# Rounding feed-forward weights to eight-bit values: GpSimd's part moved to ScalarE and VectorE, two pieces interleaved

## The chip, the cores and the metric

One core of one Trainium2 chip runs the whole program. The metric is the device time in microseconds (us) of one execution; the median of several executions is given. A profiled execution adds a trace with a start and a duration for every instruction.

## The reference

Two decoder layers work on x of shape (8, 256, 512), that is 2048 tokens of 512 values. Each layer adds a cross-attention and then a feed-forward part, both behind a layer norm. The change lies in the feed-forward part of the first layer, whose weights are rounded to eight-bit floating point before they are used:

```python
def _quantized_matmul(x, w, scale):
    wq = w.astype(jnp.float8_e4m3fn).astype(x.dtype)
    y = jnp.einsum('bsi,io->bso', x, wq)
    return y * scale
gate = jax.nn.silu(_quantized_matmul(x, gate_w, gate_scale))
up = _quantized_matmul(x, up_w, up_scale)
fuse = gate * up
return _quantized_matmul(fuse, down_w, down_scale)
```

gate_w and up_w are 512 x 1536, down_w is 1536 x 512. The rounding keeps three bits behind the leading one and the sign, with a smallest step for small values.

## The kernel before

The stages follow one another, with a barrier of all engines between two of them: load, layer norm, attention of the first layer, layer norm, feed-forward of the first layer (`ffn_stage`, the stage of this case), layer norm, attention of the second layer, layer norm, a mixture of experts.

`ffn_stage` cuts the 1536 hidden columns into NF = 12 blocks `f` of 128 and the 2048 tokens into NG = 4 groups of 512. The first group is written out as straight code; the other three run the same body in a loop. In the first group the weights of each block are also loaded and rounded, and stay in SBUF (tile `ffn_w`) for the other groups. "Step f" is block f of the first group.

The weights of a block are 128 rows of 1536 values, in two pieces of 768 (`c` = 0 and 1). Piece 0 holds the gate weights and half of the up weights, piece 1 the other half and the down weights. There is one buffer `raw[c]`, one `magic[c]` and one `raised[c]` for each piece. The rounding goes in four operations on 128x768 values:

- L1084, VectorE: keep the exponent bits of raw (a power of two), into magic
- L1087, VectorE: magic = max(magic, 2^-6) x 1.5 x 2^20
- L1089, VectorE: raised = raw + magic, which pushes the low bits out
- L1060, GpSimd: w = raised - magic, the rounded weight

SyncE loads the next block into `raw[c]` (L990 and L991 for piece 0, L994 and L995 for piece 1) as soon as L1089 has read it (`magic_made`).

The other work of a step: TensorE does 8 matmuls for gate and 8 for up (L1166, each weight against a high and a low part of the normalised tokens), and 8 for down of the step before (L1151). ScalarE makes `silu` of the gate (L1135). VectorE multiplies it with up into `fuse` (L1114). ScalarE rounds that to the matmul's own format, `fz_hi` (L1137), and GpSimd takes the rest, `fz_lo` (L1067), which the down matmuls need too. Each engine has its instructions in program order and waits on semaphores. On VectorE the rounding of block f + 1 stands ahead of `fuse` of block f; on GpSimd it stands ahead of `fz_lo` of block f.

The lines that set this order on VectorE:

```python
def body(i, add):
    for f in range(NF):
        if i is None and f + 1 < NF:
            round_up(f + 1)
```

Of the kernel before, what the change touches and what calls it, by code (L numbers as in the profile page):

```python
# [12 lines left out]
ALU = mybir.AluOpType  # L13
ACT = mybir.ActivationFunctionType
# [224 lines left out]
def attention_start(k, st, name, Wq, Wk, Wv, rms):  # L239


    nc = k.nc
    a = Parts()
    a.nkv = HB if rms else 1
    a.kvw = nkv_w = a.nkv * HD

    def sb(n, shape, dt=F32):
        return st.enter_context(nc.sbuf_tensor(f"{name}_{n}", shape, dt))

    def pair(n, shape):  # L250
        return [sb(f"{n}_hi", shape, F32R), sb(f"{n}_lo", shape, F32R)]

    a.wq, a.wkv = pair("wq", [P, KD, HB * HD]), pair("wkv", [P, KC, 2 * nkv_w])
    a.raw_a = sb("raw_a", [P, KD * HB * HD])
    a.raw_b = sb("raw_b", [P, KC, 2 * nkv_w])
    a.ctxT = sb("ctxT", [P, 2, KC, GT], F32R)
    a.wq_of = [[w[:, :, HD * h:HD * (h + 1)] for w in a.wq] for h in range(HB)]
    a.raw_wq_of = [a.raw_a[:, :].rearrange("p (k n) -> p k n", k=KD)[:, :, HD * h:HD * (h + 1)] for h in range(HB)]
    a.wkv_flat = [w[:, :, :].rearrange("p k n -> p (k n)") for w in a.wkv]
    a.raw_b_flat = a.raw_b[:, :, :].rearrange("p k n -> p (k n)")  # L260
    a.wq_in, a.wkv_in, a.ctx_in, a.w_hi, a.wq_split, a.wkv_split = (
        k.sem(f"{name}_{n}") for n in ("wq_in", "wkv_in", "ctx_in", "w_hi", "wq_split", "wkv_split"))
    wq_v = Wq.rearrange("(k p) n -> p k n", p=P)
    wk_v = Wk.rearrange("(k p) n -> p k n", p=P)
    wv_v = Wv.rearrange("(k p) n -> p k n", p=P)

    def load_wq(sp, hg):
        sp.dma_start(a.raw_a[:, :].rearrange("p (k n) -> p k n", k=KD), wq_v[:, :, bass.ds(hg * (HB * HD), HB * HD)]).then_inc(a.wq_in, 16)

    def load_wkv(sp, hg):  # L270
        at = bass.ds(hg * nkv_w, nkv_w)
        sp.dma_start(a.raw_b[:, :, 0:nkv_w], wk_v[:, :, at]).then_inc(a.wkv_in, 16)
        sp.dma_start(a.raw_b[:, :, nkv_w:2 * nkv_w], wv_v[:, :, at]).then_inc(a.wkv_in, 16)

    def load_ctx(sp, m):
        sp.dma_start(a.ctxT[:, :, :, :].rearrange("p a k t -> p (a k t)").bitcast(F32), k.ctx_split[m % NG]).then_inc(a.ctx_in, 16)

    def weights_hi(act, w, raw, *waits):

        for w_sem, level in waits:  # L280
            act.wait_ge(w_sem, level)
        nc.scalar.copy(w[0], raw).then_inc(a.w_hi, 1)

    def weights_lo(pool, w, raw, level, done):

        pool.wait_ge(a.w_hi, level)
        nc.gpsimd.tensor_tensor(w[1], raw, w[0].bitcast(F32), ALU.subtract).then_inc(done, 1)

    def sync(sp):
        load_wkv(sp, 0)  # L290
        load_wq(sp, 0)
        sp.wait_ge(k.ctx_stored, 16 * NG)
        load_ctx(sp, 0)

    def scalar(act):
        weights_hi(act, a.wkv_flat, a.raw_b_flat, (a.wkv_in, 32))
        for h in range(HB):
            weights_hi(act, a.wq_of[h], a.raw_wq_of[h], (a.wq_in, 16))

    def gpsimd(pool):  # L300
        weights_lo(pool, a.wkv_flat, a.raw_b_flat, 1, a.wkv_split)
        for h in range(HB):
            weights_lo(pool, a.wq_of[h], a.raw_wq_of[h], h + 2, a.wq_split)

    a.load_wq, a.load_wkv, a.load_ctx, a.weights_hi, a.weights_lo = load_wq, load_wkv, load_ctx, weights_hi, weights_lo
    a.sync, a.scalar, a.gpsimd = sync, scalar, gpsimd
    return a


def attention_stage(k, name, start, Wo, mask=None, gq=None, gk=None):  # L310
# [17 lines left out]
    with ExitStack() as st:  # L328
# [4 lines left out]
            return [sb(f"{n}_hi", shape, F32R), sb(f"{n}_lo", shape, F32R)]  # L333

        def sem(n):
            return k.sem(f"{name}_{n}")

        wo = pair("wo", [P, HB, D])
        qT = [pair(f"qT{h}", [P, GT]) for h in range(HB)]
# [669 lines left out]
def ffn_stage(k, start):  # L1009

    nc, banks = k.nc, k.banks
    half = 3 * D // 2
    raw, scale_rows, dsc, raw_in, scales_in = start.raw, start.scale_rows, start.dsc, start.raw_in, start.scales_in
    b_gate, b_up, b_y = banks[0:2], banks[2:4], banks[4:8]
    with ExitStack() as st:
# [3 lines left out]
        def sem(n):  # L1019
            return k.sem(f"ffn_{n}")  # L1020
# [8 lines left out]
        ysc = [r[:, 0:D] for r in raised]  # L1029
        block = st.enter_context(nc.Block())  # L1030
        scales_turned, scales_ready = sem("scales_turned"), sem("scales_ready")
        magic_chain, magic_made, w_ready = (sem(n) for n in ("magic_chain", "magic_made", "w_ready"))
        gate_made, up_made, silu_done, fuse_done, fz_hi, fz_split, y_made, y_chain, y_added = (
            sem(n) for n in ("gate_made", "up_made", "silu_done", "fuse_done", "fz_hi", "fz_split", "y_made", "y_chain", "y_added"))

        @block.sync
        def _(sp):
            with sp.Fori(0, NF - 1) as f:
                steps = start.load(sp, f + 1)
                for c in range(2):  # L1040
                    sp.wait_ge(magic_made, f * 2 + (c + 1))
                    next(steps)

        def groups(eng, body):

# [7 lines left out]

        @block.gpsimd
        def _(pool):
            def round_off(f):

                for c in range(2):
                    pool.wait_ge(magic_made, 2 * f + c + 1)
                    nc.gpsimd.tensor_tensor(w[:, f, half * c:half * (c + 1)], raised[c][:, :], magic[c][:, :], ALU.subtract).then_inc(w_ready, 1)  # L1060

            def body(i, add):
                for f in range(NF):
                    if i is None and f + 1 < NF:
                        round_off(f + 1)
                    pool.wait_ge(fz_hi, level(i, add, NF, f + 1))
                    nc.gpsimd.tensor_tensor(fz[f % 2][1][:, :], fuse[f % 2][:, :], fz[f % 2][0][:, :].bitcast(F32),  # L1067
                                            ALU.subtract).then_inc(fz_split, 1)

            round_off(0)  # L1070
            groups(pool, body)

        stats_chain = k.ln_sems[0]
# [1 line left out]
        @block.vector  # L1075
        def _(dve):

            def round_up(f):

                for c in range(2):  # L1080
                    dve.wait_ge(raw_in[c], 32 * (f + 1))
                    if f >= 1:
                        dve.wait_ge(w_ready, 2 * (f - 1) + c + 1)
                    nc.vector.tensor_scalar(magic[c][:, :].bitcast(U32), raw[c][:, :].bitcast(U32), 0x7F800000, None,  # L1084
                                            ALU.bitwise_and).then_inc(magic_chain, 1)
                    dve.wait_ge(magic_chain, 4 * f + 2 * c + 1)
                    nc.vector.tensor_scalar(magic[c][:, :], magic[c][:, :], 2.0 ** -6, 1.5 * 2.0 ** 20, ALU.max, ALU.mult).then_inc(magic_chain, 1)  # L1087
                    dve.wait_ge(magic_chain, 4 * f + 2 * c + 2)
                    nc.vector.tensor_tensor(raised[c][:, :], raw[c][:, :], magic[c][:, :], ALU.add).then_inc(magic_made, 1)  # L1089

            def add_y(i, add):

# [15 lines left out]
            def body(i, add):  # L1108
                for f in range(NF):
                    if i is None and f + 1 < NF:  # L1110
                        round_up(f + 1)
                    dve.wait_ge(up_made, level(i, add, NF, f + 1))
                    dve.wait_ge(silu_done, level(i, add, NF, f + 1))
                    nc.vector.scalar_tensor_tensor(fuse[f % 2][:, :], b_up[f % 2][:, :], scales[:, NF + f:NF + f + 1], silu[f % 2][:, :],  # L1114
                                                   ALU.mult, ALU.mult).then_inc(fuse_done, 1)
                    if i is not None and f == 0:
                        add_y(i, add - 1)
                    if i is not None and f == 2:
                        statistics(i, add - 1)

            round_up(0)
            dve.wait_ge(scales_turned, 1)
            nc.vector.tensor_copy(scales[:, :], b_gate[0][:, 0:2 * NF]).then_inc(scales_ready, 1)
            groups(dve, body)
# [4 lines left out]

        @block.scalar  # L1130
        def _(act):
            def body(i, add):
                for f in range(NF):
                    act.wait_ge(gate_made, level(i, add, NF, f + 1))
                    nc.scalar.activation(silu[f % 2][:, :], b_gate[f % 2][:, :], ACT.Silu, scale=scales[:, f:f + 1]).then_inc(silu_done, 1)  # L1135
                    act.wait_ge(fuse_done, level(i, add, NF, f + 1))
                    nc.scalar.copy(fz[f % 2][0][:, :], fuse[f % 2][:, :]).then_inc(fz_hi, 1)  # L1137

            act.wait_ge(scales_ready, 1)
            groups(act, body)  # L1140

# [557 lines left out]
def decoder_layers(nc, x, ctx_1024, mask, w0, f0, w1, m1, out):  # L1699
    with ExitStack() as st:  # L1700
        k = Parts()
        k.nc = nc
        k.sem = lambda n: st.enter_context(nc.semaphore(n))
        k.banks = [st.enter_context(nc.psum_tensor(f"bank{i}", [P, 512], F32)) for i in range(8)]
        k.x_sb = st.enter_context(nc.sbuf_tensor("x_sb", [P, NT, D], F32))
        k.xnT_hi = st.enter_context(nc.sbuf_tensor("xnT_hi", [P, KD, T], F32R))
# [52 lines left out]
```

## Time and profile before

| | us |
|---|---|
| median of 3 runs | 2400.26 (2398.65 to 2401.52) |
| the profiled execution, its own time | 2404.99 |
| its span in the trace | 2402.8 |
| first matmul of the feed-forward stage to the end of the first group's rounding | 806 to 902 |
| the other three groups | 902 to 1107 |

A duration read from the trace belongs to the execution of 2404.99 us. Times are counted from the start of the span. PE is TensorE's matmuls, PEld its weight loads, DVE is VectorE, ACT is ScalarE, POOL is GpSimd, SPq is the queue of SyncE that issues transfers. An engine counts as busy while an instruction of its own is under way, also where that instruction is held up after it has started.

### The profile page before, as it was taken

The numbers are of one execution on the slowest core, as the hardware profiler recorded it, in microseconds if no ns is written. First come the engines' busy times: TensorE is split into PE (matmuls) and PEld (weight loads), VectorE is DVE, ScalarE is ACT, GpSimd is POOL, SyncE is SP. The second block draws the span as 40 slices with busy tenths as digits, with TensorE's granted clock in tenths as the row PEclk, the third lists the DMA queues.
The fourth block names the chain that finished last, engine by engine and source line by source line (L and its number), as shares of the span: only waits on it lengthen the run. The fifth ranks groups of instructions, "written<-read, shape, count | busy, mean of one in ns | idle before, by whom it ended". The sixth has DMA issues, their size and how long they took to land. (4 is left out here: it accounts for less than half of the span.)

```text
span 2402.8 us, 38656 instructions
## 1 busy us (share of the span) xinstructions
PE 2179.4 (91%) x12367; PEld 1888.2 (79%) x12367; DVE 1595.1 (66%) x3802; ACT 1208.3 (50%) x3284; POOL 594.5 (25%) x1194
## 2 busy tenths in 40 slices
PE   4999999999997679996999999999999998479993
PEld 4898998898886457775788888888888887268882
DVE  5777777777777992225466666666666666667776
ACT  3445555455553312223566666666666664247772
POOL 1010000000000462222333323343333321025441
PEclk8999999999999899998899999999999998779997
DMA  6112112121110220001112111111112110258886
GB/s 240 50 61 74 61 49 74 61 74 48 61 62 1 81 82 1 0 0 35 53 45 73 58 44 52 47 66 44 52 44 74 49 36 1 74 213 290 289 277 260
DMA packets 74346, 195.51 MB, mean 81 GB/s; under 512 B 8432, under 2 KB 39176, under 8 KB 61472
## 3 DMA queue, kind: packets, MB, share of 16 engines
q1 hardware_dynamic: 64416, 173.60, 20.5%
q0 software_dynamic: 7680, 16.80, 2.1%
q10 hardware_dynamic: 2176, 4.19, 0.5%
q8 instruction: 37, 0.61, 0.1%
q14 instruction: 37, 0.30, 0.0%
HBM read 177.78 MB, written 25.17 MB: 84 GB/s over the span
## 5 line engine op out<-in xcount | busy, mean ns | idle before, releaser
L502 PE MATMUL bank<-l_wkv_hi,l_ctxT 128*128 128x256 f32 (+1 forms) x1024 | 280.4, 346 | 9.5 <-PEq L135 9.0
L791 DVE TENSOR_TENSOR l_v_lo<-bank,l_v_hi 128x128 fp32r<-128x128 f32 (+1 forms) x256 | 91.6, 358 | 223.4 <-ACT l_v_hi L688 222.1
L791 DVE TENSOR_TENSOR l_pT_lo<-bank,l_pT_hi 128x512 fp32r<-128x512 f32 x256 | 175.1, 684 | 81.7 <-ACT l_pT_hi L713 81.7
L502 PE MATMUL bank<-l_wo_hi,l_oT_hi 128*128 128x512 f32 x528 | 217.7, 412 | 2.8 <-DVE l_oT_lo L791 2.8
L707 ACT ACTIVATE l_probs<-l_scored,l_nbias 128x256 f32<-128x256 f32 x256 | 128.2, 501 | 166.6 <-DVE l_nbias L844 163.2
L502 PE MATMUL bank<-xnT_hi,l_wq_hi 128*128 128x512 f32 x512 | 210.4, 411 | 0.0
L502 PE MATMUL bank<-l_wo_lo,l_oT_hi 128*128 128x512 f32 x528 | 209.2, 396 | 0.0
L502 PEld LDWEIGHTS bank<-l_wkv_hi,l_ctxT 128*128 128x128 f32 x1024 | 184.3, 194 | 30.9 <-issue 9.4
L502 PE MATMUL bank<-l_wo_hi,l_oT_lo 128*128 128x512 f32 x528 | 208.3, 394 | 0.0
L502 PE MATMUL bank<-xnT_hi,l_wq_lo 128*128 128x512 f32 x512 | 203.3, 397 | 0.0
L502 PE MATMUL bank<-xnT_lo,l_wq_hi 128*128 128x512 f32 x512 | 202.5, 395 | 0.0
L713 ACT CAST l_pT_hi<-bank 128x512 fp32r<-128x512 f32 x256 | 150.7, 589 | 75.4 <-PE bank L569 75.4
L707 ACT ACTIVATE l_probs<-bank,l_nbias,l_rr 128x256 f32<-128x256 f32 x256 | 142.7, 565 | 86.1 <-DVE l_nbias L834 86.1
L1166 PE MATMUL bank<-xnT_hi,ffn_w 128*128 (+1 forms) x384 | 156.1, 406 | 29.9 <-POOL ffn_w L1060 24.3
L873 DVE TENSOR_TENSOR x_sb<-bank,x_sb 128x512 f32<-128x512 f32 x264 | 175.5, 680 | 3.5 <-PE bank L502 3.3
L502 PE MATMUL bank<-l_wkv_lo,l_ctxT 128*128 128x256 f32 (+1 forms) x512 | 175.0, 342 | 0.0
L859 DVE TENSOR_SCALAR l_probs<-l_probs,l_rden 128x256 f32<-128x256 f32 x512 | 166.5, 368 | 9.0
L502 PE MATMUL bank<-l_pT_hi,l_v_hi 128*128 128x256 f32 x520 | 154.5, 297 | 13.1 <-DVE l_pT_lo L791 13.1
L569 PE MATMUL bank<-ident,l_probs 128*128 128x128 f32 x1024 | 156.0, 275 | 5.9 <-DVE l_probs L859 5.9
L1166 PE MATMUL bank<-xnT_lo,ffn_w 128*128 (+1 forms) x384 | 152.0, 396 | 0.0
L791 DVE TENSOR_TENSOR l_qT_lo<-bank,l_qT_hi 128x512 fp32r<-128x512 f32 x128 | 87.9, 687 | 95.0 <-ACT l_q L676 79.0
L502 PE MATMUL bank<-l_kT_hi,l_qT_hi 128*128 128x256 f32 x512 | 147.6, 288 | 2.9 <-DVE l_kT_lo L791 2.2
(254 smaller groups left out, 5973.0 us busy)
## 6 DMA issues: line engine op xcount, KB each, us to landing
l_ctxT<-ctx_split SPq DMA_DIRECT2D x64, 1024.0 KB, 4.8
moe_raw_gu<-in_L_ffn_gate_up_proj SPq DMA_DIRECT2D x32, 1024.0 KB
moe_raw_dn<-in_L_ffn_down_proj SPq DMA_DIRECT2D x32, 512.0 KB
l_raw_a<-in_L_xattn_Wq SPq DMA_DIRECT2D x16, 512.0 KB, 5.7
l_raw_a<-in_L_xattn_Wo SPq DMA_DIRECT2D x16, 512.0 KB, 5.3
x_sb<-in_x SPq DMA_DIRECT2D x4, 1024.0 KB, 11.4
ctx_split<-ct SPq DMA_DIRECT2D x4, 1024.0 KB, 11.1
xn_rows<-xn SPq DMA_DIRECT2D x16, 256.0 KB, 2.4
```

Source lines behind the costliest of these rows:

```text
L502: mm = nc.tensor.matmul(out, a[x], b[y], start=(i == 0), stop=(i == n - 1))
L569: mm = nc.tensor.transpose(b_pt[:, S * s + P * t:S * s + P * (t + 1)], probs[u % 2][:, t, P * s:P * (s + 1)], k.ident[:, :])
L707: ins = nc.scalar.activation(probs[u % 2][:, t, :], src, ACT.Exp, bias=nbias[:, i:i + 1], scale=scale, accum_out=rsum[:, i:i + 1])
L713: nc.scalar.copy(pT[0][:, :, :].rearrange("p s q -> p (s q)"), b_pt[:, :]).then_inc(pT_hi, 1)
L791: nc.vector.tensor_tensor(pair[1], src, pair[0].bitcast(F32), ALU.subtract).then_inc(done, 1)
L859: ins = nc.vector.tensor_scalar(row, row, rden[:, 2 * u + t:2 * u + t + 1], None, ALU.mult)
L873: nc.vector.tensor_tensor(row, b_q[t % 2][:, :], row, ALU.add).then_inc(y_added, 1)
L1166: mm = nc.tensor.matmul(out[f % 2][:, :], w[:, f, first + P * c:first + P * (c + 1)], part[:, c, at], start=(c == 0 and part is k.xnT_hi), ...
```

## The change

The rounding is written anew in four operations with the same values as result:

- L1134 of the changed kernel, ScalarE: magic = raw x 2^20
- L1076, VectorE: keep magic's exponent bits and set the top mantissa bit (1.5 times a power of two)
- L1080, VectorE: raised = max(magic, 1.5 x 2^14) - raw
- L1084, VectorE: w = max(magic, 1.5 x 2^14) - raised

GpSimd has no part in it any more. VectorE does each operation for both pieces before it goes to the next one. SyncE loads the next block into `raw[c]` when L1080 has read it (`raised_made`). ScalarE's scaling waits for the transfer (`raw_in`) and for the rounding of the block before to be through with magic (`w_ready`). Besides, the two attention stages now share one set of semaphores, which SyncE clears at the end of its work in the feed-forward stage.

```diff
@@ attention_start, attention_stage
-        k.sem(f"{name}_{n}") for n in ("wq_in", "wkv_in", "ctx_in", "w_hi", "wq_split", "wkv_split"))
+        k.layer_sem(n) for n in ("wq_in", "wkv_in", "ctx_in", "w_hi", "wq_split", "wkv_split"))
@@ ffn_stage
+    MAGIC_FLOOR = 1.5 * 2.0 ** 14
@@ SyncE
                 for c in range(2):
-                    sp.wait_ge(magic_made, f * 2 + (c + 1))
+                    sp.wait_ge(raised_made, f * 2 + (c + 1))
                     next(steps)
+            for s in k.layer_sems.values():
+                sp.sem_clear(s)
@@ GpSimd
-            def round_off(f):
-
-                for c in range(2):
-                    pool.wait_ge(magic_made, 2 * f + c + 1)
-                    nc.gpsimd.tensor_tensor(w[:, f, half * c:half * (c + 1)], raised[c][:, :], magic[c][:, :], ALU.subtract).then_inc(w_ready, 1)
-
             def body(i, add):
                 for f in range(NF):
-                    if i is None and f + 1 < NF:
-                        round_off(f + 1)
                     pool.wait_ge(fz_hi, level(i, add, NF, f + 1))
@@ VectorE
-            def round_up(f):
+            def round_off(f):
 
                 for c in range(2):
-                    dve.wait_ge(raw_in[c], 32 * (f + 1))
-                    if f >= 1:
-                        dve.wait_ge(w_ready, 2 * (f - 1) + c + 1)
-                    nc.vector.tensor_scalar(magic[c][:, :].bitcast(U32), raw[c][:, :].bitcast(U32), 0x7F800000, None,
-                                            ALU.bitwise_and).then_inc(magic_chain, 1)
-                    dve.wait_ge(magic_chain, 4 * f + 2 * c + 1)
-                    nc.vector.tensor_scalar(magic[c][:, :], magic[c][:, :], 2.0 ** -6, 1.5 * 2.0 ** 20, ALU.max, ALU.mult).then_inc(magic_chain, 1)
-                    dve.wait_ge(magic_chain, 4 * f + 2 * c + 2)
-                    nc.vector.tensor_tensor(raised[c][:, :], raw[c][:, :], magic[c][:, :], ALU.add).then_inc(magic_made, 1)
+                    dve.wait_ge(scaled, 2 * f + c + 1)
+                    nc.vector.tensor_scalar(magic[c][:, :].bitcast(U32), magic[c][:, :].bitcast(U32), 0x7F800000, 0x00400000,
+                                            ALU.bitwise_and, ALU.bitwise_or).then_inc(magic_made, 1)
+                for c in range(2):
+                    dve.wait_ge(magic_made, 2 * f + c + 1)
+                    nc.vector.scalar_tensor_tensor(raised[c][:, :], magic[c][:, :], MAGIC_FLOOR, raw[c][:, :],
+                                                   ALU.max, ALU.subtract).then_inc(raised_made, 1)
+                for c in range(2):
+                    dve.wait_ge(raised_made, 2 * f + c + 1)
+                    nc.vector.scalar_tensor_tensor(w[:, f, half * c:half * (c + 1)], magic[c][:, :], MAGIC_FLOOR, raised[c][:, :],
+                                                   ALU.max, ALU.subtract).then_inc(w_ready, 1)
@@ ScalarE
+            def scale_up(f):
+
+                for c in range(2):
+                    act.wait_ge(raw_in[c], 32 * (f + 1))
+                    if f >= 1:
+                        act.wait_ge(w_ready, 2 * (f - 1) + c + 1)
+                    nc.scalar.activation(magic[c][:, :], raw[c][:, :], ACT.Copy, scale=2.0 ** 20).then_inc(scaled, 1)
+
             def body(i, add):
                 for f in range(NF):
+                    if i is None and f + 1 < NF:
+                        scale_up(f + 1)
                     act.wait_ge(gate_made, level(i, add, NF, f + 1))
...
+            scale_up(0)
             act.wait_ge(scales_ready, 1)
             groups(act, body)
```

ScalarE's instructions at the start of the stage were, before:

```order
L1130 UNCONDITIONAL_BRANCH
L1135 ACT_TABLE_LOAD
L1135 ACTIVATE ffn_silu<-bank,ffn_scales 128x512
L1137 CAST ffn_fz_hi<-ffn_fuse 128x512
L1135 ACTIVATE ffn_silu<-bank,ffn_scales 128x512
L1137 CAST ffn_fz_hi<-ffn_fuse 128x512
```

and now are:

```order
L1126 UNCONDITIONAL_BRANCH
L1134 ACTIVATE ffn_magic<-ffn_raw 128x768 x4
L1141 ACT_TABLE_LOAD
L1141 ACTIVATE ffn_silu<-bank,ffn_scales 128x512
L1143 CAST ffn_fz_hi<-ffn_fuse 128x512
L1134 ACTIVATE ffn_magic<-ffn_raw 128x768 x2
L1141 ACTIVATE ffn_silu<-bank,ffn_scales 128x512
L1143 CAST ffn_fz_hi<-ffn_fuse 128x512
L1134 ACTIVATE ffn_magic<-ffn_raw 128x768 x2
```

The four scalings at the front are those of blocks 0 and 1; from then on the two scalings of block f + 2 stand right behind `fz_hi` (the CAST) of block f, and there is one table load as before. VectorE's instructions at the same place were, before, from the end of block 0's rounding to `fuse` of block 0:

```order
L1123 COPY ffn_scales<-bank 128x24
L1084 TENSOR_SCALAR ffn_magic<-ffn_raw 128x768
L1087 TENSOR_SCALAR ffn_magic<-ffn_magic 128x768
L1089 TENSOR_TENSOR ffn_raised<-ffn_raw,ffn_magic 128x768
L1084 TENSOR_SCALAR ffn_magic<-ffn_raw 128x768
L1087 TENSOR_SCALAR ffn_magic<-ffn_magic 128x768
L1089 TENSOR_TENSOR ffn_raised<-ffn_raw,ffn_magic 128x768
L1114 SCALAR_TENSOR_TENSOR ffn_fuse<-bank,ffn_scales,ffn_silu 128x512
```

and now, with what each of them waits for:

```order
L1119 COPY ffn_scales<-bank 128x24 [waits ffn_scales_turned]
L1076 TENSOR_SCALAR ffn_magic<-ffn_magic 128x768 [waits ffn_scaled] x2
L1080 SCALAR_TENSOR_TENSOR ffn_raised<-ffn_magic,ffn_raw 128x768 [waits ffn_magic_made] x2
L1084 SCALAR_TENSOR_TENSOR ffn_w<-ffn_magic,ffn_raised 128x768 [waits ffn_raised_made] x2
L1110 SCALAR_TENSOR_TENSOR ffn_fuse<-bank,ffn_scales,ffn_silu 128x512 [waits ffn_silu_done,ffn_up_made]
L1076 TENSOR_SCALAR ffn_magic<-ffn_magic 128x768 [waits ffn_scaled] x2
```

VectorE still does six operations for a block, of which four now read two tensors and two read one; the first two of a block wait for ScalarE.

## Rows read from the trace of the kernel before

**Rows 1.** The page, part 1: busy us, share of the span, instructions.

```profile
PE 2179.4 (91%) x12367; PEld 1888.2 (79%) x12367; DVE 1595.1 (66%) x3802; ACT 1208.3 (50%) x3284; POOL 594.5 (25%) x1194
```

**Rows 2.** Windows: stretch, its length, busy us per engine, granted clock, DMA share, GB/s.

```profile
860.00:868.40 8.40, 6.04 (x26) 4.32 (x25) 8.26 (x8) 1.21 (x2) 5.46 (x3) 1.00 0.31 94
...
806.00:902.00 96.00, 71.44 (x274) 51.92 (x275) 91.03 (x80) 15.34 (x24) 61.88 (x34) 0.97 0.30 87
902.00:1107.00 205.00, 202.65 (x871) 162.68 (x869) 53.31 (x73) 47.73 (x73) 47.23 (x37) 1.00 0.00 0
```

**Rows 3.** Timeline, stage's first instruction and one step: start, duration, engine, line, operation.

```profile
800.40 0.56 DVE L1084 TENSOR_SCALAR ffn_magic<-ffn_raw 128x768 uint32<-128x768 uint32 x1 [0.32 <-PEq L135]
...
880.71 0.75 DVE L1114 SCALAR_TENSOR_TENSOR ffn_fuse<-bank,ffn_scales,ffn_silu 128x512 f32<-128x512 f32 x1
...
880.87 1.82 POOL L1060 TENSOR_TENSOR ffn_w<-ffn_raised,ffn_magic 128x768 fp32r<-128x768 f32 x1 [1.49 <-DVE ffn_raised L1089]
880.95 0.37 SPq L994 DMA_DIRECT2D ffn_raw<-in_L_ffn_up_w  x1
...
881.37 1.74 DVE L1084 TENSOR_SCALAR ffn_magic<-ffn_raw 128x768 uint32<-128x768 uint32 x1
881.48 0.62 ACT L1137 CAST ffn_fz_hi<-ffn_fuse 128x512 fp32r<-128x512 f32 x1 [7.22 <-DVE ffn_fuse L1114]
881.54 0.35 SPq L995 DMA_DIRECT2D ffn_raw<-in_L_ffn_down_w  x1
882.01 0.68 ACT L1135 ACTIVATE ffn_silu<-bank,ffn_scales 128x512 f32<-128x512 f32 x1
882.66 1.60 POOL L1067 TENSOR_TENSOR ffn_fz_lo<-ffn_fuse,ffn_fz_hi 128x512 fp32r<-128x512 f32 x1
...
883.14 1.53 DVE L1087 TENSOR_SCALAR ffn_magic<-ffn_magic 128x768 f32<-128x768 f32 x1
...
884.71 0.96 DVE L1089 TENSOR_TENSOR ffn_raised<-ffn_raw,ffn_magic 128x768 f32<-128x768 f32 x1
...
885.75 2.06 POOL L1060 TENSOR_TENSOR ffn_w<-ffn_raised,ffn_magic 128x768 fp32r<-128x768 f32 x1 [1.49 <-DVE ffn_raised L1089]
885.86 0.37 SPq L990 DMA_DIRECT2D ffn_raw<-in_L_ffn_gate_w  x1
886.17 2.05 DVE L1087 TENSOR_SCALAR ffn_magic<-ffn_magic 128x768 f32<-128x768 f32 x1
886.33 0.45 SPq L991 DMA_DIRECT2D ffn_raw<-in_L_ffn_up_w  x1
```

**Rows 4.** Single lines: count, duration ns min/median/max, first and last start us, shapes.

```profile
L282 ACT CAST l_wq_hi<-l_raw_a x32: 603/620/648, 41.2 to 1905.6; 128x512 fp32r<-128x512 f32 x32
...
L282 ACT CAST l_wo_hi<-l_raw_a x16: 1041/1045/1059, 87.7 to 1955.4; 128x1024 fp32r<-128x1024 f32 x16
...
L1562 DVE SCALAR_TENSOR_TENSOR moe_prob<-moe_pick,moe_prob x1: 425/425/425, 2085.0 to 2085.0; 128x256 f32<-128x256 f32 x1
...
L1692 DVE SCALAR_TENSOR_TENSOR x_sb<-moe_raw_gu,moe_m,x_sb x16: 743/751/753, 2373.0 to 2398.8; 128x512 f32<-128x512 f32 x16
...
L1098 DVE TENSOR_TENSOR x_sb<-ffn_raised,x_sb x16: 691/692/1836, 908.8 to 1113.2; 128x512 f32 x12, 128x512 f32<-128x512 f32 x4
```

**Rows 5.** Transfers of the weights: us from issue to landing, all, and one ahead of the stage.

```profile
DMA to landing us min/median/max: 2.1/2.7/3.6
...
ffn_raw<-in_L_ffn_down_w SPq DMA_DIRECT2D x1, 256.0 KB, 3.6
```

**Rows 6.** Timeline, the copy of the scales, fuse of blocks 0 and 10, down matmuls of block 10.

```profile
806.00 0.17 DVE L1123 COPY ffn_scales<-bank 128x24 f32<-128x24 f32 x1
...
813.23 0.74 DVE L1114 SCALAR_TENSOR_TENSOR ffn_fuse<-bank,ffn_scales,ffn_silu 128x512 f32<-128x512 f32 x1
...
897.56 0.74 DVE L1114 SCALAR_TENSOR_TENSOR ffn_fuse<-bank,ffn_scales,ffn_silu 128x512 f32<-128x512 f32 x1
...
901.56 0.40 PE L1151 MATMUL bank<-ffn_w,ffn_fz_hi 128*128 128x512 f32 x1
```

More of the change, by code:

```diff
@@ L335, in sem @@
         def sem(n):
-            return k.sem(f"{name}_{n}")
+            return k.layer_sem(n)
         wo = pair("wo", [P, HB, D])
@@ L1031, in ffn_stage @@
         scales_turned, scales_ready = sem("scales_turned"), sem("scales_ready")
-        magic_chain, magic_made, w_ready = (sem(n) for n in ("magic_chain", "magic_made", "w_ready"))
+        scaled, magic_made, raised_made, w_ready = (sem(n) for n in ("scaled", "magic_made", "raised_made", "w_ready"))
         gate_made, up_made, silu_done, fuse_done, fz_hi, fz_split, y_made, y_chain, y_added = (
@@ L1068, in body @@
                                             ALU.subtract).then_inc(fz_split, 1)
-            round_off(0)
             groups(pool, body)
@@ L1110, in body @@
                     if i is None and f + 1 < NF:
-                        round_up(f + 1)
+                        round_off(f + 1)
                     dve.wait_ge(up_made, level(i, add, NF, f + 1))
@@ L1119, in body @@
                         statistics(i, add - 1)
-            round_up(0)
+            round_off(0)
             dve.wait_ge(scales_turned, 1)
@@ L1703, in decoder_layers, with layer_sem @@
         k.sem = lambda n: st.enter_context(nc.semaphore(n))
+        k.layer_sems = {}
+        def layer_sem(n):
+            if n not in k.layer_sems:
+                k.layer_sems[n] = k.sem(f"l_{n}")
+            return k.layer_sems[n]
+        k.layer_sem = layer_sem
         k.banks = [st.enter_context(nc.psum_tensor(f"bank{i}", [P, 512], F32)) for i in range(8)]
```

## The prediction

> **What bounds the kernel now.** The page's first part says that TensorE is busy for 91% of the span and VectorE for 66% [rows 1]. That is a mean over stages, so I went to the windows of the stage that is changed. After 902 us TensorE is busy for 202.65 of 205 us [rows 2]: the three looped groups are bound by matmuls, one per 205 / 881 = 0.233 us (the 871 recorded ones at 0.2327 each fill their 202.65). In the first group it is busy for 71 of 96 us and VectorE for 91 [rows 2]; in one step of about 8.4 us VectorE is busy for 8.26, TensorE for 6.04, GpSimd for 5.46 and ScalarE for 1.21 [rows 2]. So VectorE sets the pace of the first group, and a step cannot go below TensorE's 24 matmuls, 24 x 0.233 = 5.6 us.
>
> The timeline of a step shows what VectorE's 8.26 us are [rows 3]. A one-input operation on 128x768 takes 0.56 us where GpSimd is idle (the first row of the group), but the three that follow take 1.74, 1.53 and 2.05 us, and each of these three ends 0.41 or 0.42 us after a GpSimd instruction: 881.37 + 1.74 = 883.11 against 880.87 + 1.82 = 882.69; 883.14 + 1.53 = 884.67 against 882.66 + 1.60 = 884.26; 886.17 + 2.05 = 888.22 against 885.75 + 2.06 = 887.81. VectorE's one-input operations are held until GpSimd's instruction is over, and then run. That is 1.18 + 0.97 + 1.49 = 3.64 us of holding in each step. Two of the three holds come from GpSimd's rounding, which the change removes; the third comes from `fz_lo`, which stays.
>
> **What the change removes and adds.** A naive sum gives VectorE's own work: two one-input operations at 0.56, four two-input operations at 0.96 (the price of the addition in [rows 3]), and `fuse` at 0.75, less 7 overlaps of 0.09 (881.37 is 0.09 ahead of the end of `fuse` at 880.71 + 0.75): 1.12 + 3.84 + 0.75 - 0.63 = 5.1 us. That would leave TensorE's 5.6 as the bound. It is not my forecast, because of the order on ScalarE: the scaling of block f + 2 stands behind `fz_hi` of block f, which waits for `fuse` of block f, and VectorE's next instruction after that same `fuse` waits for the scaling. Let `fuse` of block f start at 0 and follow both engines through one step.
>
> - ScalarE: `fz_hi` starts at 0.77 (881.48 - 880.71) and the next independent instruction 0.53 later (882.01 - 881.48), so the first scaling starts at 1.30. The nearest rows are casts from SBUF, 0.62 us for 512 columns and 1.045 for 1024 [rows 4]; 768 lies half-way, 0.83. It ends at 2.13. The second starts at 2.04 and ends at 2.87.
> - GpSimd: `fz_lo` starts 0.08 after `fz_hi` (the distance between 884.71 + 0.96 and 885.75), at 1.47, and lasts 47.23 / 37 = 1.28 us undisturbed [rows 2], until 2.75.
> - VectorE: the first one-input operation (with the exponent's and the top bit) could start at 2.16, finds GpSimd at work and ends at 2.75 + 0.42 = 3.17. The second starts at 3.09 and ends at 3.65. The four two-input operations start at 3.56 and every 0.87 after; the last starts at 6.17 and ends at 7.13, and the next `fuse` starts at 7.04.
>
> So a step takes 7.04 us if the weights are there. **The transfers** are asked for later than before, since SyncE now waits for the second operation on raw, not the first one in turn. The first subtraction ends at 3.56 + 0.96 = 4.52, 2.52 ahead of the next `fuse`. By the spacings of [rows 3] (0.19 to the first issue, 0.47 to the second, some 0.5 to the third, 0.59 to the fourth) the last transfer is issued 1.8 us later, at -0.7. Landing takes 2.7 us in the median, 3.6 at most, and the 3.6 is that of the one load whose transfers all went out back to back [rows 5], as these nearly will. Piece 1 is there at 2.0 to 2.9; its scaling wants to start at 2.04. At 2.9 it ends at 3.7 instead of 2.87, the second one-input operation starts at 3.76 instead of 3.09, and the step is 7.7. Between the two I take a landing of 3.1 us: piece 1 at 2.4, scaled at 3.23, the second one-input operation at 3.26, 0.17 us late. I forecast **7.2 us a step**.
>
> **What hides the rest.** Behind VectorE's new wait stand six rounding operations and `fuse`; TensorE's gate of the next block waits for them, and that is in the step. Behind ScalarE's wait for a transfer stands `silu`, ready at 3.5 to 4.4 and needed only at 7.04. TensorE has 5.6 us of work in 7.2; its cover is VectorE's chain. The down matmuls wait for `fz_lo` at 2.75, about when gate and up (3.7 us from -0.73, the end of the first piece's last operation) are through at 3.0. The table load stays one, as the order shows. The 36 semaphore clears on SyncE are new, at the end of its queue: even at the 0.45 us of a transfer's issue [rows 3] they are 16 us, beside 205 us in which it has nothing to do [rows 2]. The price of the four two-input operations: [rows 4] has the same kind with two SBUF inputs and a plain number at 0.425 us for 256 columns, and one with a per-partition number at 0.751 for 512, where a plain sum takes 0.692; a plain sum has 0.96 for 768. 0.425, 0.692 and 0.96 lie on one line of 1.04 ns a column, so I take 0.96; at worst it is 0.06 more, 0.24 a step. They too can be held by GpSimd (the sum of [rows 4] took 1.836 once, against 0.692), but here `fz_lo` is over at 2.75 and they start at 3.56. If the two-bit operation loses its fast form and takes 0.96 like the others, it is no longer held, and the step grows by some 0.3. Below, 6.85 is the bound, with no hold and prompt transfers.
>
> A rule of the Trainium skill speaks against this change. The Trainium skill, Vector Engine (DVE) Microarchitecture Reference, Points that are easy to get wrong, says that an operation of this kind on two SBUF sources that are not bf16 runs at half throughput. The rows above show no such thing: 0.425 us is the line of the plain sum. By the rule the sum would be that of the first rival.
>
> **The sum.** Ten steps lie between `fuse` of block 0 and of block 10: (897.56 - 813.23) / 10 = 8.43 us each [rows 6]. At 7.2 they give 10 x 1.23 = 12.3 us. At the start, the two scalings and six operations of block 0 end with the copy of the scales at about 806.0, as now [rows 6]; `fuse` of block 0 then comes at 812.9 to 813.2, as the second block's transfers land, and I count 0.2. At the end, TensorE begins the down matmuls of block 10 4.00 us after its `fuse` now (901.56 - 897.56, [rows 6]); with gate from -0.73 it will be 3.05, which gives 0.95. From there TensorE runs without a gap. 12.3 + 0.2 + 0.95 = 13.4 us. The profiled execution took 2404.99, so 2391.6 in its terms; the median of the runs is 4.7 lower, 2400.26, and gives **2386.8**.
>
> **The rivals.**
> 1. *The two-input operations cost double, and the kernel gets slower.* At twice the 1.04 ns per column each takes 0.96 + 0.80 = 1.76; the last ends at 3.56 + 3 x 1.67 + 1.76, so `fuse` comes at 10.24. Ten steps lose 18.1, the end gains 1: 2417. It decides from 1.29 us on (a step of 8.53). Against it stand the three prices above; for it only that no row has this very form at 768. 5%. It is the case of the Trainium skill's rule above (Vector Engine (DVE) Microarchitecture Reference).
> 2. *No change.* The hand-over between ScalarE and VectorE costs more than I see: three waits in front of each scaling, transfers later than 3.6, and slower operations together. A step of 8.0 to 8.9 gives 2395.5 to 2405, within 0.2% (4.8 us, about what a measurement of this kernel can tell from none). For it: the hand-over adds two engine changes that the trace of before has nowhere in this form. 5%.
> 3. *The hand-over costs nothing, TensorE becomes the bound.* A step of 5.6 gives 10 x 2.83 = 28 us, and 1 at the two ends: 2371. It needs the scaling to run ahead of `fuse`, and the order says that it can't. 4%.
>
> That the change does not do what it says is no rival here: GpSimd has only `fz_lo` left in this stage, in the order of the instructions.
>
> **How the numbers follow.** My own case has 86%; its bounds are 6.85 a step (2383) and 7.95 (late transfers and 0.06 more on each operation: 4.8 + 1 gained, 2394.4). With the spread of the runs shown, some 1.5 us either way, and a part of the second rival the range is 2380 to 2397. It leaves out the third rival, the first and half of the second. Faster by over 0.2%: 0.86 + 0.04 = 0.90; within: 0.05; slower: 0.05.
>
> **What would show it.** Right: in a step VectorE idle for about 1.4 us after `fuse`, its releaser the scaling; the first one-input operation held and ending some 0.4 behind `fz_lo`, the second at 0.56; two-input operations at 0.96; scalings at 0.83; a `fuse` every 7.0 to 7.7 us. Wrong: two-input operations over 1.0 (rival 1), ScalarE waiting for transfers for more than a few tenths in each step, or `fuse` every 5.6 us with TensorE never idle (rival 3).

## The result and the profile after

| | before | after |
|---|---|---|
| median, us | 2400.98 (8 runs, 2398.65 to 2402.72) | 2395.50 (8 runs, 2392.76 to 2400.03) |
| ratio, 95% interval | | 0.9978 (0.9968 to 0.9989) |
| span of the profiled execution | 2402.8 | 2394.6 |

The change gains 5.5 us, 0.22%, where 13.4 was forecast. The time lies inside the range, at the edge of rival 2.

The page of the changed kernel, part 1, answers to [rows 1]:

```profile
PE 2173.5 (91%) x12367; PEld 1885.7 (79%) x12367; DVE 1564.7 (65%) x3802; ACT 1227.2 (51%) x3308; POOL 543.3 (23%) x1170
```

GpSimd has 24 instructions less and ScalarE 24 more, as planned. `fuse` of blocks 0 to 11 starts at 814.86, 822.56, 830.20, 837.94, 845.75, 853.31, 862.83, 870.63, 878.16, 885.79, 894.22 and 897.57. Eight of the ten steps take 7.53 to 7.81 us (mean 7.68), two take 9.52 and 8.43. The timeline of the changed kernel shows a usual step, then the parts that matter of the long one (start, duration, engine, line; in brackets the idle time before and what ended it):

```profile
843.42 0.37 SPq L990 DMA_DIRECT2D ffn_raw<-in_L_ffn_gate_w  x1
843.89 0.45 SPq L991 DMA_DIRECT2D ffn_raw<-in_L_ffn_up_w  x1
...
844.59 0.37 SPq L994 DMA_DIRECT2D ffn_raw<-in_L_ffn_up_w  x1
...
845.17 0.34 SPq L995 DMA_DIRECT2D ffn_raw<-in_L_ffn_down_w  x1
...
845.75 0.74 DVE L1110 SCALAR_TENSOR_TENSOR ffn_fuse<-bank,ffn_scales,ffn_silu 128x512 f32<-128x512 f32 x1
...
847.05 0.84 ACT L1134 ACTIVATE ffn_magic<-ffn_raw 128x768 f32<-128x768 f32 x1
847.22 1.29 POOL L1062 TENSOR_TENSOR ffn_fz_lo<-ffn_fuse,ffn_fz_hi 128x512 fp32r<-128x512 f32 x1 [6.51 <-ACT ffn_fz_hi L1143]
...
847.92 1.01 DVE L1076 TENSOR_SCALAR ffn_magic<-ffn_magic 128x768 uint32<-128x768 uint32 x1 [1.43 <-ACT ffn_magic L1134]
...
848.48 0.85 ACT L1134 ACTIVATE ffn_magic<-ffn_raw 128x768 f32<-128x768 f32 x1 [0.59 <-DMA ffn_raw<-in_L_ffn_down_w]
...
849.36 0.56 DVE L1076 TENSOR_SCALAR ffn_magic<-ffn_magic 128x768 uint32<-128x768 uint32 x1 [0.43 <-ACT ffn_magic L1134]
...
849.84 1.82 DVE L1080 SCALAR_TENSOR_TENSOR ffn_raised<-ffn_magic,ffn_raw 128x768 f32<-128x768 f32 x2
...
851.58 1.82 DVE L1084 SCALAR_TENSOR_TENSOR ffn_w<-ffn_magic,ffn_raised 128x768 fp32r<-128x768 f32 x2
...
852.74 0.35 SPq L995 DMA_DIRECT2D ffn_raw<-in_L_ffn_down_w  x1
...
853.31 0.74 DVE L1110 SCALAR_TENSOR_TENSOR ffn_fuse<-bank,ffn_scales,ffn_silu 128x512 f32<-128x512 f32 x1
...
858.00 0.84 ACT L1134 ACTIVATE ffn_magic<-ffn_raw 128x768 f32<-128x768 f32 x1 [2.54 <-DMA ffn_raw<-in_L_ffn_down_w]
...
862.19 0.77 PE L1173 MATMUL bank<-xnT_hi,ffn_w 128*128 128x512 f32 x1 [3.71 <-DVE ffn_w L1084]
...
862.83 0.75 DVE L1110 SCALAR_TENSOR_TENSOR ffn_fuse<-bank,ffn_scales,ffn_silu 128x512 f32<-128x512 f32 x1
```

The reader can follow the predicted chain: the first scaling 1.30 after `fuse`, VectorE idle for 1.43, the first operation held until 0.42 after `fz_lo` (848.93 against 848.51), the second free at 0.56, the four two-input operations at about 0.95. One row is not as forecast: the second scaling starts 2.73 after `fuse`, not 2.04 to 2.4, and what it waited for is the last load. It was issued at 845.17 and was needed at 847.8. In the long step it was issued at 852.74 and arrived 5.2 us later.

The waits of ScalarE in 806 to 905 (total us, times, longest) show it for every block:

```profile
ACT ffn_magic L1134 <- DMA ffn_raw<-in_L_ffn_down_w: 12.4, 11, 2.8
```

and the answer for the tile `ffn_raw` shows the landing of all loads, which was 2.1/2.7/3.6 in [rows 5]:

```profile
DMA to landing us min/median/max: 2.6/3.0/5.2
```

### The profile page after: what moved, and what is told of

Its sections match the earlier page's. It is cut to its first block and busy times, and to the rows that moved or that the text cites. A ratio compares the mean times of both kernels' runs of the same rounds, so it can differ in the third digit from the quotient of the medians.

```text
span 2394.6 us, 38691 instructions
## 1 busy us (share of the span) xinstructions
PE 2173.5 (91%) x12367; PEld 1885.7 (79%) x12367; DVE 1564.7 (65%) x3802; ACT 1227.2 (51%) x3308; POOL 543.3 (23%) x1170
```

## The experiments

The kernel before ran at 2401.31 us beside e1_ahead, e2_apart, e3_vector and e4_first, at 2400.6 beside e5_lo and e6_sems, and at 2402.39 (one run) beside e7_shift, e8_shift2 and e9_one_piece, which ran once each. "A step" is the distance between two starts of `fuse`.

**e1_ahead: the loads one step earlier.** The changed kernel with two sets of raw buffers; to make room there is one `silu` buffer, and `down_scale` is loaded late into a raw buffer. SyncE's loop over the blocks is written out.

```diff
-    a.raw = [st.enter_context(nc.sbuf_tensor(f"ffn_raw{i}", [P, half], F32)) for i in range(2)]
+    a.raw = [[st.enter_context(nc.sbuf_tensor(f"ffn_raw{s}{i}", [P, half], F32)) for i in range(2)] for s in range(2)]
...
-                    sp.wait_ge(raised_made, f * 2 + (c + 1))
+                    if f >= 2:
+                        sp.wait_ge(raised_made, 2 * (f - 2) + c + 1)
```

> The changed kernel with two sets of raw buffers, so that each block's weights are asked for one step earlier (room: one silu buffer in place of two, which ScalarE's order keeps apart anyway, and down_scale loaded late into a raw buffer). Theory A, the landing of the second piece's transfers sets the step: ScalarE never waits for a transfer after the first blocks, the second one-input operation follows the first, a step takes 7.05 us instead of 7.94 on average, fuse of block 0 comes some 2 us earlier; 11 us in all, 2384. Rival B, the hand-over between ScalarE and VectorE itself costs more than counted: the step stays at 7.6 or more, 2392 to 2395.

2383.26 us, ratio 0.9932 (0.9918 to 0.9945). Every step takes 7.05 us, from 811.71 to 882.20. The loads still land in 2.6/3.2/5.2 us, but nothing waits for them. The timeline of this kernel:

```profile
839.91 0.74 DVE L1122 SCALAR_TENSOR_TENSOR ffn_fuse<-bank,ffn_scales,ffn_silu 128x512 f32<-128x512 f32 x1
...
841.21 1.58 ACT L1148 ACTIVATE ffn_magic<-ffn_raw 128x768 f32<-128x768 f32 x2
...
842.09 1.48 DVE L1088 TENSOR_SCALAR ffn_magic<-ffn_magic 128x768 uint32<-128x768 uint32 x2 [1.43 <-ACT ffn_magic L1148]
...
846.97 0.74 DVE L1122 SCALAR_TENSOR_TENSOR ffn_fuse<-bank,ffn_scales,ffn_silu 128x512 f32<-128x512 f32 x1
```

The two scalings run back to back, VectorE's two first operations too. So the hand-over, the hold and the prices were right, and the landing was what the changed kernel lost by.

**e9_one_piece: fewer loads at a time.** The changed kernel without the loads of piece 0 after block 0; every later block rounds block 0's values there.

```diff
-                steps = start.load(sp, f + 1)
-                for c in range(2):
-                    sp.wait_ge(raised_made, f * 2 + (c + 1))
-                    next(steps)
+                steps = start.load(sp, f + 1, (1,))
+                sp.wait_ge(raised_made, f * 2 + 2)
+                next(steps)
```

> The changed kernel without the loads of piece 0 after block 0 (piece 0 of every later block is rounded from block 0's values, so the output is not the reference's). Theory: piece 1's loads land late in every step because the four loads of a block are under way together. Alone, the last load lands in 2.5 to 2.9 us as in the kernel before, ScalarE no longer waits for it in the usual steps, and a step takes 7.0 to 7.2 us instead of 7.68; the total is about 2388 to 2390. Rival: a landing of 3.2 to 3.5 is what a load takes here in any case; then it stays, and the step stays at 7.4 to 7.7 less what an earlier issue (some 0.3) gives.

One run, 2383.24 us. Ten steps of 7.05, from 812.47 to 882.97. The last load lands in 2.6 to 2.8 in all eleven blocks, also beside an instruction packet, as the transfers in 846 to 852 show:

```profile
q8 instruction: 1, 0.02, 1.0%
...
ffn_raw<-in_L_ffn_down_w SPq DMA_DIRECT2D x1, 256.0 KB, 2.8
```

ScalarE waits for it once, for 0.93 us at block 1. The load is also issued some 0.3 earlier here, 0.9 ahead of `fuse`; that alone would not do, as 3.3 after this issue is still later than the scaling wants it. So a landing of 3.2 to 3.5 is the price of four loads under way together. In the kernel before, the two pairs were issued 3.5 us and more apart, and the last load of such a pair landed in 2.5 to 3.0.

**e7_shift and e8_shift2: the three late blocks.** In the changed kernel the last loads of blocks 1, 7 and 11 land late, and beside each the transfers show an instruction packet. For block 7, in 850.9 to 858.5:

```profile
q8 instruction: 1, 0.02, 0.8%
...
ffn_raw<-in_L_ffn_down_w SPq DMA_DIRECT2D x1, 256.0 KB, 5.2
```

The page counts 38 such packets with 0.62 MB, so 16 KB each. The experiment puts TensorE instructions that do nothing for the result into the layer norm ahead of the stage (64 transposes in e7_shift, 32 in e8_shift2; each is two instructions, a weight load and a matmul):

```diff
+            if turn == 1:
+                for _ in range(64):
+                    nc.tensor.transpose(banks[2 * TG - 1][0:32, 0:32], k.ident[0:32, 0:32], k.ident[0:32, 0:32])
             for t in range(NT):
                 wait_normed(pe, t)
```

> The changed kernel with 64 more 32x32 transposes (128 instructions) on TensorE in the layer norm ahead of the stage, into a bank that is overwritten later; TensorE is idle there for about 10 us. In the changed kernel the last load of blocks 1, 7 and 11 lands late (5.2, 5.2, 4.2 us; the other eight 3.2 to 3.5), and a 16 KB instruction packet falls into the same stretch each time, six and four blocks apart. Theory C: the packets are a fetch of TensorE's instructions (some 50 a block) and they, not the block, make the loads late. Moved 128 instructions ahead, the packets and the late loads come two or three blocks earlier: near blocks 4 or 5 and 8 or 9; block 1 lands in 3.2 to 3.6, fuse of block 0 comes at about 813 instead of 814.86. Total 2392 to 2395. Rival D: the late loads belong to the blocks or to another cause, and stay at blocks 1, 7 and 11.

> The same with 32 transposes (64 instructions), half the shift. Theory C: packets and late loads one or two blocks earlier than in the changed kernel: blocks 5 or 6 and 9 or 10. Rival D: blocks 1, 7 and 11 as they were.

Landing of the last load, us, by block (an asterisk: a 16 KB packet in the same stretch):

| block | 1 | 2 | 3 | 4 | 5 | 6 | 7 | 8 | 9 | 10 | 11 |
|---|---|---|---|---|---|---|---|---|---|---|---|
| changed kernel | 5.2* | 3.4 | 3.4 | 3.5 | 3.5 | 3.3 | 5.2* | 3.5 | 3.2 | 3.4 | 4.2* |
| e8_shift2 | 3.6 | 3.4 | 3.3 | 3.1 | 4.1* | 3.1 | 3.3 | 3.5 | 3.2 | 4.7* | 3.5 |
| e7_shift | 3.1 | 3.4 | 3.3 | 5.0* | 3.2 | 3.5 | 3.3 | 3.2 | 4.1* | 3.1 | 3.4 |

The packets and the late loads moved together, by one or two blocks for 64 instructions and by two or three for 128. Rival D fell: the lateness belongs to the fetch of TensorE's instructions, not to the block. All seven blocks with a packet land in 4.1 to 5.2, the other 26 in 3.1 to 3.6. The Trainium skill, Runtime: NRT & Kernel Launch, Instruction fetch mechanics, says that instructions are refilled in blocks of 16 KB by a DMA queue of the engine's own, and that crossing a block costs one queue step, mostly hidden. The size agrees; in these three kernels a weight load beside such a refill lands some 0.8 to 1.9 us later.

The other kernels bear this out with three more late loads beside a 16 KB packet (5.2 in e1_ahead, 5.1 and 5.4 in e5_lo), and show two exceptions. In e4_first a packet fell beside the last load of block 7, 2.8 us after its issue, and the load landed in 3.4. In e1_ahead the last load of block 6 landed in 4.7 with only an 8 KB packet of another instruction queue beside it, as the transfers in 831 to 837 show:

```profile
q14 instruction: 1, 0.01, 0.3%
...
ffn_raw<-in_L_ffn_down_w SPq DMA_DIRECT2D x1, 256.0 KB, 4.7
```

By what way a packet delays a load was not tried.

With block 1 free of the packet, `fuse` of block 0 comes at 813.87 in e8_shift2 and at 814.51 in e7_shift, in a stage that began 0.62 and 1.73 later (the first two-bit operation at 801.29 and 802.40 against 800.67): 813.25 and 812.78 in the changed kernel's terms, as against 814.86. The totals are 2391.36 and 2399.32 us, where 2392 to 2395 was expected of e7_shift. The 8 us between them do not lie in this stage: its last `fz_lo` starts at 1099.9 and 1100.8 (1101.4 in the changed kernel). Most of it, 5.6 us, is the second attention stage, which is the same code and takes (from its first TensorE instruction to that of the layer norm behind it) 904.3 us in e8_shift2 and 909.9 in e7_shift (909.6 in the kernel before, 906.7 in the changed one); why it varies is open.

**e2_apart: no interleaving.** The changed kernel with the three VectorE operations of piece 0 ahead of those of piece 1.

```diff
                                             ALU.bitwise_and, ALU.bitwise_or).then_inc(magic_made, 1)
-                for c in range(2):
                     dve.wait_ge(magic_made, 2 * f + c + 1)
...
-                for c in range(2):
                     dve.wait_ge(raised_made, 2 * f + c + 1)
```

> The changed kernel with the two pieces one after the other on VectorE (three operations on piece 0, then three on piece 1), transfers as in the changed kernel. Theory A: the second piece is not needed until some 5 us behind fuse, so late transfers cost little; the operations now wait for one another, which adds 0.12 to each of four; a step of 7.5 to 7.6 and the time at 2391 to 2392, a little faster than the changed kernel. Rival B: interleaving is what saves time, and taking it away adds its 0.5 us to each step of 7.9; 8.4, 2400.

2389.41 us, ratio 0.9953 (0.994 to 0.9967), 7.54 a step: the step is as expected, the time 1.6 us below. In this order piece 0's buffer comes free one operation earlier and piece 1's one later, so the loads go out in pairs and land in 2.1/2.7/3.8; and piece 1's scaling is not needed before VectorE's fourth operation, instead of its second. Interleaving, a part of the change, costs 6 us as long as there is one raw buffer for each piece.

**e3_vector: GpSimd's operation to VectorE, and nothing else.** The kernel before with its fourth rounding operation on VectorE; ScalarE has no part.

```diff
-                    nc.gpsimd.tensor_tensor(w[:, f, half * c:half * (c + 1)], raised[c][:, :], magic[c][:, :], ALU.subtract).then_inc(w_ready, 1)
...
+                    dve.wait_ge(magic_made, 2 * f + c + 1)
+                    nc.vector.tensor_tensor(w[:, f, half * c:half * (c + 1)], raised[c][:, :], magic[c][:, :], ALU.subtract).then_inc(w_ready, 1)
```

> The kernel before with its last rounding step moved from GpSimd to VectorE, no part for ScalarE, no interleaving. Theory A: the chain costs 3.1 us a piece on VectorE, 6.9 with fuse, and fz_lo holds an operation for 1.1: 8.0 us a step, 2396, so taking the work off GpSimd is worth as much as the whole change. Rival B, the scaling on ScalarE is what gains: a step of 8.4 or more, 2400.

2391.17 us, ratio 0.9964 (0.9951 to 0.9978), 7.72 a step. This is less than I expected: the one operation that is held costs 0.96 (1.92 against 0.96), not 1.1, and the other seven with `fuse` take 6.76, not 6.9. The timeline of this kernel:

```profile
837.88 0.56 DVE L1078 TENSOR_SCALAR ffn_magic<-ffn_magic 128x768 f32<-128x768 f32 x1
...
838.11 1.46 POOL L1059 TENSOR_TENSOR ffn_fz_lo<-ffn_fuse,ffn_fz_hi 128x512 fp32r<-128x512 f32 x1 [6.25 <-ACT ffn_fz_hi L1130]
838.48 1.92 DVE L1080 TENSOR_TENSOR ffn_raised<-ffn_raw,ffn_magic 128x768 f32<-128x768 f32 x1
```

Taking GpSimd away is thus worth 10 us by itself, and the rest of the change (the scaling on ScalarE, the interleaving, the later loads) gave 4 to 5 of them back.

**e4_first: the scaling ahead of `fuse`.** e1_ahead with the scalings of block f + 2 ahead of `fz_hi` of block f.

```diff
-                    if i is None and f + 1 < NF:
-                        scale_up(f + 1)
                     act.wait_ge(gate_made, level(i, add, NF, f + 1))
...
+                    if i is None and f + 2 < NF:
+                        scale_up(f + 2)
                     act.wait_ge(fuse_done, level(i, add, NF, f + 1))
```

> As the kernel with loads one step earlier, and ScalarE scales block f + 2 ahead of fz_hi of block f instead of behind it. Theory A, with the transfers out of the way ScalarE's order is what keeps the step above TensorE's 5.6: VectorE goes on right behind fuse, a step of 5.6 to 5.8, TensorE without gaps, 2370 to 2373. Rival B, VectorE's operations themselves are the bound: a step near 7, 2384.

2377.39 us, ratio 0.9907 (0.9892 to 0.9922). Steps of 5.07 to 8.71, 6.29 on average: better than e1_ahead, less than expected. The timeline of this kernel shows what I had left out:

```profile
839.26 1.82 DVE L1092 SCALAR_TENSOR_TENSOR ffn_raised<-ffn_magic,ffn_raw 128x768 f32<-128x768 f32 x2
839.27 4.67 POOL L1074 TENSOR_TENSOR ffn_fz_lo<-ffn_fuse,ffn_fz_hi 128x512 fp32r<-128x512 f32 x1 [4.95 <-ACT ffn_fz_hi L1157]
...
841.00 1.81 DVE L1096 SCALAR_TENSOR_TENSOR ffn_w<-ffn_magic,ffn_raised 128x768 fp32r<-128x768 f32 x2
...
844.00 0.50 PE L1173 MATMUL bank<-ffn_w,ffn_fz_hi 128*128 128x512 f32 x1 [1.43 <-POOL ffn_fz_lo L1074]
```

Now VectorE's two-input operation started 0.01 ahead, and `fz_lo` took 4.67 instead of 1.3: it ends at 843.94, 1.13 after the fourth of them (842.81), and TensorE waits for it. This comes in three of the first ten blocks. The Trainium skill, SBUF — State Buffer, SBUF: two separate sides, says that a VectorE operation with two SBUF inputs and a GpSimd operation that reads SBUF exclude each other for a whole instruction, the first one going first. The row agrees, and shows that four such operations in a row kept GpSimd out between them too.

**e5_lo: `fz_lo` on VectorE.** e4_first with `fz_lo` of the first group between VectorE's two-bit operations and its subtractions, in place of GpSimd.

```diff
+            def lo_part(f):
+
+                dve.wait_ge(fz_hi, f + 1)
+                nc.vector.tensor_tensor(fz[f % 2][1][:, :], fuse[f % 2][:, :], fz[f % 2][0][:, :].bitcast(F32),
+                                        ALU.subtract).then_inc(fz_split, 1)
...
+                if f >= 2:
+                    lo_part(f - 2)
```

> As the kernel with earlier loads and ScalarE's scaling ahead of fz_hi, and in the first group fz_lo is made on VectorE, between the two-bit operations and the subtractions, not on GpSimd. In that kernel's trace GpSimd's fz_lo, 1.28 us by itself, lasted up to 4.67 beside VectorE's two-input operations, and TensorE waited for it. Theory A: with no GpSimd work left in the first group nothing is held; VectorE's own sum is 5.64 us a step beside TensorE's 5.6; a step of 5.6 to 5.8, 2370 to 2373. Rival B: the hand-over from ScalarE's fz_hi back to VectorE stops it in turn; a step of 6.2 or more, 2377 or slower.

2372.49 us, ratio 0.9882 (0.9867 to 0.9897), the best version. Nine of the ten steps take 5.67 or 5.68 us, the first 5.89. Its window of 812 to 880 (busy us of TensorE, its weight loads, VectorE, ScalarE and GpSimd, granted clock) shows TensorE as the bound, for the first time in the first group:

```profile
812.00:880.00 68.00, 68.00 (x291) 53.65 (x290) 61.72 (x87) 31.10 (x45) 0.98 (x1) 1.00 0.34 99
```

TensorE is busy for 49.53 us of that stretch in the kernel before, for 52.87 in the changed one, 57.08 in e1_ahead and 62.10 in e4_first.

**e6_sems: the shared semaphores alone.** The kernel before with the attention stages' shared semaphores and their clears.

```diff
+            for s in k.layer_sems.values():
+                sp.sem_clear(s)
```

> The kernel before with only the shared semaphores of the attention stages and their 36 clears on SyncE. Theory A: they cost nothing, 2399 to 2403 as before. Rival B: part of what the change fell short by lies here; slower than the kernel before by 3 us or more.

2399.74 us, ratio 0.9997 (0.9987 to 1.0006): no difference, as the prediction had it.

## Why the prediction missed

- **Right: the prices.** Scalings 0.827 to 0.848 us (0.83 forecast), two-input operations 0.950 to 0.954 (0.96), the two-bit operation 0.56 where it is free, one table load. Rival 1 fell. The rule of the Trainium skill, Vector Engine (DVE) Microarchitecture Reference, Points that are easy to get wrong, would give the estimate of that rival, 1.76; the measured 0.95 decides against it here.
- **Right: the order and the hold.** VectorE idle for 1.43 us on the scaling (about 1.4), the first operation held to 0.42 behind `fz_lo`. With the weights there in time the step is 7.05 (e1_ahead), 7.04 forecast. Down matmuls of block 10 begin 3.16 after its `fuse` (3.05).
- **Wrong: the landing of the last load**, "Between the two I take a landing of 3.1 us". I saw that the loads would go out nearly back to back, but I took a value between the median of loads in pairs and the single 3.6, although that 3.6 was the only row of the new situation. The usual landing is 3.2 to 3.5, and ScalarE waits for it 0.55 to 0.84 in each step, which the prediction had named as a sign of being wrong. The step is 7.68 instead of 7.2, which is 10 x 0.48 = 4.8 us; the prediction's own case of a 3.6 landing had 7.7. Of the 0.48, some 0.3 is the landing (mean 3.4) and 0.12 the issue, 0.58 ahead of `fuse` instead of 0.7, since the third issue follows the second by 0.70 where I had some 0.5.
- **Missed: the fetch of instructions.** Three of eleven blocks land at 4.2 to 5.2, beyond the 3.6 that I took as the most. Two of them make the long steps, (9.52 - 7.68) + (8.43 - 7.68) = 2.6 us; the first one delays `fuse` of block 0 to 814.86, so the start loses 1.6 where 0.2 was to be gained, 1.8 us. In the kernel before, the same packets cost nothing that anything waited for.

4.8 + 2.6 + 1.8, and 0.1 at the end, are 9.3 of the 13.4; the trace has the other 4.2 (901.56 in [rows 6] against 897.38 for the down matmuls of block 10). Of these, 0.6 is there before the stage begins (TensorE's first instruction in it starts at 800.40 and at 799.81). By the last `fz_lo` of the stage the distance is 5.1 (1106.45 against 1101.35), and the medians differ by 5.5. Rival 2 named "transfers later than 3.6" as one of its causes and got 5%: that cause came true in three blocks, its slower operations and dearer waits did not.

## What to carry to other kernels

When a change moves the last reader of a load buffer later, work out the time between request and need anew, and hold it against the slowest landing of loads that overlap in the same way, not against the median of loads that went out alone. Where the slowest such landing does not fit, a second buffer can be worth more than a shorter chain: here it gave 12 us, more than the change itself. And before work is moved between GpSimd and VectorE, look which of the two starts first in each step, since either one can hold the other.

## What the hardware showed that I had not expected

The hold between GpSimd and VectorE works both ways: 4.67 us for a `fz_lo` of 1.3 in e4_first. A fetch of TensorE's instructions made the last of four overlapping loads land 0.8 to 1.9 us later in seven of seven blocks of three kernels. With a pair of loads alone it landed in 2.8 (e9_one_piece), but there the packet came 0.4 to 0.5 us ahead of the landing; what an earlier one does to a pair is not shown. And TensorE's granted clock fell while TensorE was idle for 3.71 us in the long step, as the windows of the changed kernel show (columns as above):

```profile
850.00:858.00 8.00, 6.25 (x27) 4.78 (x27) 5.07 (x6) 1.37 (x2) 1.29 (x1) 1.00 0.34 100
858.00:866.00 8.00, 4.29 (x12) 3.11 (x11) 5.69 (x7) 2.97 (x5) 1.28 (x1) 0.70 0.34 98
866.00:874.00 8.00, 8.00 (x32) 6.39 (x32) 5.70 (x7) 3.27 (x5) 1.29 (x1) 0.87 0.35 98
```

Its matmuls took 0.63 us at the 1.2 GHz level against 0.40 at 2.4. The next step was 7.80 all the same, as TensorE had some 2 us to spare in each usual step. The length of one idle time does not settle when this happens: the clock was at the lower level from 830.6 to 833.9 too, behind an idle time of 1.87 us, and stayed up behind those of 2.53 (block 1) and 2.63 (block 11).
